# Tokens scaled before they are turned, a reordered program, and a drain cut into ten chunks

## What was changed

- Tokens are scaled where tokens lie on the partitions (GpSimd), then turned by TensorE and copied by ScalarE. The turned tokens xT and the spreading of the roots are gone; every group of tokens has a load of its own with no wait for a slot.
- The loop over kk becomes a written order per engine: a fill, a loop over g, and a drain.
- For the last three groups the third layer norm's root is a power on GpSimd, not Ln, Exp and a Newton step.
- The last part works in ten chunks (six of eight sequences, four of four). Gelu's table is loaded by hand before the first Gelu, Gelus and selections stand between the last groups' work, and three of the early additions go to GpSimd.
- The input and the output lie as (token, sequence, feature).

```diff
+CHUNKS = [(0, 8), (8, 16), (16, 24), (24, 32), (32, 40), (40, 48), (48, 52), (52, 56), (56, 60), (60, 64)]
+EARLY_CHUNKS = 6
...
             load_tokens(0)
+            load_context(0)
             load_mask()
-            load_turned(0)
             load_tokens(1)
+            load_tokens(2)
             load_bias()
-            load_turned(1)
+            load_tokens(6)
             store_mask()
-            load_context(0)
+            load_tokens(4)
+            load_tokens(3)
+            load_mask_rows(1)
+            load_mask_rows(2)
+            load_tokens(5)
+            load_context(1)
+            load_mask_rows(0)
             load_map()
-            load_mask_rows(0)
-            load_tokens(2)
-            load_context(1)
-            load_mask_rows(1)
-            load_turned(2)
-            for g in range(2, NG):
-                load_tokens(g + 1)
-                load_context(g)
-                load_mask_rows(g)
-                load_turned(g + 1)
-                if g == 2:
-                    load_rest()
-            for n in range(NG // 2):
-                sp.wait_ge(finished, n + 1)
-                sp.dma_start(out[n], result(n)).then_inc(stored, 16)
-            sp.wait_ge(stored, 16 * (NG // 2))
+            load_context(2)
+            load_mask_rows(3)
+            load_rest()
+            load_context(3)
+            for g in range(7, 16):
+                load_tokens(g)
+                load_context(g - 3)
+                load_mask_rows(g - 3)
+            load_context(13)
+            load_mask_rows(13)
+            load_context(14)
+            load_mask_rows(14)
+            load_context(15)
+            load_mask_rows(15)
+            store(0)
+            store(2)
+            store(3)
+            store(1)
+            store(4)
+            store(5)
+            store(8)
+            store(9)
+            store(7)
+            store(6)
+            sp.wait_ge(stored, 16 * len(CHUNKS))
...
-            def scale_turned(g):
-                if not has(g):
-                    return
-                pool.wait_ge(xT_loaded[g % UL], landed(g))
-                wait_group(pool, root_ready, g)
-                wait_slot(pool, h_done, g)
-                nc.gpsimd.tensor_tensor(flat(xTs[:, g % U]), flat(xT_in[:, g % UL]), flat(root_all[:, g % UL]),
-                                        ALU.mult).then_inc(xTs_ready, 1)
+            nc.gpsimd.memset(neg_half[:], -0.5).then_inc(filled, 1)
+
+            def cast_mask():
+                pool.wait_ge(mask_nat_loaded, 16)
+                nc.gpsimd.tensor_copy(mask_nat[:], mask_int[:]).then_inc(mask_cast, 1)
+
+            def scale1(g):
+
+                if not has(g):
+                    return
+                wait_root(pool, rstd_ready, g, LN1)
+                wait_slot(pool, xn1_turned, g)
+                nc.gpsimd.tensor_tensor(slot(xn1, g), rows(xs, g), stat(rstd, g, LN1).unsqueeze(2).broadcast_to([P, size(g), D]),
+                                        ALU.mult).then_inc(xn1_ready, 1)
...
+            def late_root(k):
+
+                g = k - TRAIL
+                if k == NG:
+                    pool.wait_ge(filled, 1)
+                wait_group(pool, bn3_done, g)
+                nc.gpsimd.tensor_scalar(spread[:, g, 0:size(g)], stat(bn, g, LN3)[:, :, 2], 1.0 / D, EPS, ALU.mult,
+                                        ALU.add).then_inc(late_spread, 1)
+                pool.wait_ge(late_spread, k - NG + 1)
+                nc.gpsimd.tensor_tensor(stat(rstd, g, LN3), spread[:, g, 0:size(g)], neg_half[:, 0:size(g)],
+                                        ALU.pow).then_inc(late_roots, 1)
+
+            def pool_add(c):
+                add_stream(pool, nc.gpsimd, c)
+
+            cast_mask()
+            scale1(0)
+            scale1(1)
+            add_bias(0)
+            scale1(2)
+            add_bias(1)
+            mask_context(0)
+            centre2(0)
+            scale1(3)
+            mask_context(1)
+            mask_context(2)
+            centre2(1)
+            add_bias(2)
+            mask_context(3)
+            add_bias(3)
+            scale1(4)
+            centre2(2)
+            scale1(5)
+            mask_context(4)
+            sum_x2(0)
+            centre2(3)
+            add_bias(4)
+            mask_context(5)
+            scale1(6)
+            add_bias(5)
+            sum_x2(1)
+            for g in range(7, 15):
+                centre2(g - 3)
+                add_bias(g - 1)
+                mask_context(g - 1)
+                sum_x2(g - 5)
+                scale1(g)
+            centre2(12)
+            add_bias(14)
+            scale1(15)
+            sum_x2(10)
+            centre2(13)
+            mask_context(14)
+            mask_context(15)
+            add_bias(15)
+            sum_x2(11)
+            centre2(14)
+            sum_x2(12)
+            centre2(15)
+            sum_x2(13)
+            late_root(16)
+            sum_x2(14)
+            keep(12)
+            late_root(17)
+            sum_x2(15)
+            keep(13)
+            late_root(18)
+            pool_add(1)
+            pool_add(3)
+            pool_add(5)
+            keep(14)
+            keep(15)
...
-            def copy_roots(g):
-                if not has(g):
-                    return
-                wait_group(act, roots_turned, g)
-                wait_slot(act, xTs_ready, g, UL)
-                nc.scalar.activation(flat(root_all[:, g % UL]), flat(h_ps[:]), ACT.Copy).then_inc(root_ready, 1)
+                nc.scalar.activation(rows(c_mapped, g)[:, :, 0:D], m_view[:, 0:size(g)], ACT.Copy).then_inc(mapped_ready, 1)
+
+            def copy_xn1(g):
+                if not has(g):
+                    return
+                wait_group(act, xn1_turned, g)
+                wait_slot(act, h_done, g)
+                nc.scalar.activation(slot(xn1T, g), h_ps[:, 0:size(g)], ACT.Copy).then_inc(xn1T_ready, 1)
...
+            def load_gelu():
+                nc.scalar.preload_act_table_set("gelu_apprx_tanh_and_others")
+
+            def gelu(c):
+                act.wait_ge(gate_ready, groups_to(c))
+                nc.scalar.activation(result(c), result(c), ACT.Gelu_apprx_tanh).then_inc(gelu_ready, 1)
+
...
+            for g in range(7, 15):
+                copy_x2(g - 7)
+                copy_x1(g - 3)
+                copy_probs(g - 4)
+                clip_attended(g - 5)
+                norm3(g - 6)
+                copy_gate(g - 7)
+                copy_mapped(g - 1)
+                exponentials(g - 3)
+                guess(g - 2)
+                copy_xn1(g)
...
+            load_gelu()
+            copy_probs(15)
+            clip_attended(14)
+            gelu(0)
+            copy_x2(12)
+            gelu(1)
+            norm3(13)
+            clip_attended(15)
+            gelu(2)
+            copy_gate(12)
+            gelu(3)
+            copy_x2(13)
+            norm3(14)
+            copy_gate(13)
+            gelu(4)
+            copy_x2(14)
+            norm3(15)
+            gelu(5)
+            copy_gate(14)
+            copy_x2(15)
+            gelu(6)
+            gelu(7)
+            copy_gate(15)
+            gelu(8)
+            gelu(9)
...
+            def late_shift(k):
+                g = k - TRAIL
+                dve.wait_ge(late_roots, k - NG + 1)
+                nc.vector.scalar_tensor_tensor(stat(shift, g, LN3), stat(bn, g, LN3)[:, :, 1], -1.0, stat(rstd, g, LN3), ALU.mult,
+                                               ALU.mult).then_inc(shift_ready, 1)
...
+            def select(c):
+
+                lo, hi = CHUNKS[c]
+                if c < EARLY_CHUNKS:
+                    dve.wait_ge(gelu_ready, c + 1)
+                    dve.wait_ge(drop_ready, 1)
                 else:
-                    dve.wait_ge(gelu_ready, pair + 1)
-                nc.vector.tensor_tensor(result(pair), result(pair), stream(pair), ALU.add).then_inc(finished if first else summed_here, 1)
-
-            for kk in range(FIRST, LAST + 1):
-                scale_attended(kk - 6)
-                if kk - 6 == NG - 1:
-                    rank(0, 0, 4)
-                newton(kk - 4)
-                scan(kk - 2)
-                if kk - 2 == 0:
-                    sum_bias()
-                    make_columns()
-                stats2(kk - 3)
-                maximum(kk - 4)
-                stats1(kk)
-                if kk - 0 == 0:
-                    invert_decay()
-                if kk - 0 == 1:
-                    scale_w_out()
-                    scan_bias()
-                stats3(kk - 6)
-                if kk - 6 == NG - 3:
-                    gather(0)
-                sum_x1(kk - 2)
-                invert(kk - 5)
-                if kk - 6 == NG:
-                    rank(0, 4, CHAIN)
-
+                    dve.wait_ge(summed[c], 1)
+                    dve.wait_ge(drop_ready, 2)
+                    dve.wait_ge(kept_ready, groups_to(c) - EARLY)
```

(302 more changed lines are left out.)

343 lines of the change are left out of this document (202 added, 141 removed).

## The computation

```python
x = x + recurrent(layernorm(x))   # h = x W_in^T + b_in; state = sigmoid(a)*state + b*h over the tokens; y W_out^T + b_out
x = x + attend(layernorm(x))      # scores = x ctx^T, softmax(scores * mask) * mask, weighted context, map_W, relu
x = x + block(layernorm(x))       # a router scores tokens; the best 96 of 128 go through gelu(x W_block), 32 stay as they are
```

## Baseline

| | |
|---|---|
| median of three runs | 189.13 us |
| the profiled execution: time / span | 188.6 us / 186.8 us |
| busy: TensorE, VectorE, ScalarE, GpSimd | 126.0, 146.3, 126.6, 102.5 us |
| 20 us to 30 us: TensorE, VectorE, ScalarE, GpSimd busy | 5.47, 9.08, 2.04, 6.50 us of 10 |
| 90 us to 110 us: the same four | 20.00, 19.52, 19.54, 16.73 us of 20 |
| 160 us to 170 us: the same four | 2.07, 8.07, 7.22, 0.00 us of 10 |
| granted TensorE clock, 0 to 140 us / 160 to 187 us | 1.00 / 0.50 of full speed |
| one Gelu over a pair of groups; one selection; one addition | 1.06, 1.31, 1.20 us |
| one multiplication of 128x512 on GpSimd | 1.27 us |
| one pass of a 128x512 copy on ScalarE | 0.59 us |

### Profiler output for the unedited kernel

One profiled execution on the slowest core, in us unless ns is written; L12 is line 12 of the kernel. 1 busy time (PEld: TensorE's weight loads), 2 busy tenths in 40 slices (PEclk: granted clock), 3 DMA queues, 4 the chain that ended last, 5 costly groups with the idle time before them and its releaser, 6 DMA issues.

```text
span 186.8 us, 3129 instructions
## 1 busy us (share of the span) xinstructions
PE 126.0 (67%) x936; PEld 110.4 (59%) x936; DVE 146.3 (78%) x381; ACT 126.6 (68%) x297; POOL 102.5 (55%) x97
## 2 busy tenths in 40 slices
PE   1205747799989999999999999997855236500000
PEld 1104426678888898998998998996744224400000
DVE  1500599989999999999999999997473954599990
ACT  3400214457999999999999999999996269591000
POOL 4005396768987987977977977954202732000000
PEclk9999999999999999999999999999999965555555
DMA  4866854653365255256253000000000000135737
GB/s 103 270 157 197 229 160 145 207 203 147 111 191 182 82 194 181 58 189 189 59 207 136 33 4 0 2 4 2 0 0 0 0 0 0 57 113 171 220 119 225
DMA packets 19288, 21.24 MB, mean 114 GB/s; under 512 B 2119, under 2 KB 15175, under 8 KB 19271
## 3 DMA queue, kind: packets, MB, share of 16 engines
q1 hardware_dynamic: 18695, 20.96, 36.0%
q10 hardware_dynamic: 576, 0.07, 0.3%
HBM read 16.71 MB, written 4.32 MB: 113 GB/s over the span
## 4 chain that ended last, share of the span: by engine, by line
PE 43%; DVE 25%; ACT 14%; DMA 7%; issue 7%; DVEq 1%; POOL 1%; SPq 0%; ACTq 0%; POOLq 0%
PE wide L856 7%; PE m_ps L829 6%; PE o_ps L818 6%; PE wide L872 5%; PE h_ps L808 5%; ACT xn L498 5%; PE s_ps L838 4%; DVE gate L692 3%; DMA mask_all<-masks 3%; PE h_ps L776 3%; DVE yT L591 3%; DVE att L608 2%; DVE rstd L582 2%; DVE refining L580 2%; DMA masks<-mask_nat 2%
## 5 line engine op out<-in xcount | busy, mean ns | idle before, releaser
L615 DVE BATCH_NORM_STATS2 bn<-xs 128x6 f32<-128x256 f32 x96 | 35.1, 417 | 4.9 <-DMA xs<-in_x 3.5
L393 POOL TENSOR_TENSOR xs<-att,xs 128x512 f32<-128x512 f32 x16 | 20.4, 1275 | 25.7 <-ACT att L506 25.7
L498 ACT ACTIVATE xn<-xs,shift,rstd 128x128 f32<-128x128 f32 x64 | 26.4, 483 | 5.3 <-DVE shift L584 5.2
L591 DVE TENSOR_TENSOR_SCAN yT<-decay_row,h_ps 128x512 f32<-128x512 f32 x16 | 19.4, 1213 | 11.0 <-PE h_ps L808 11.0
L367 POOL TENSOR_TENSOR c_masked<-cT_in,mask_all 128x480 f32<-128x480 f32 x16 | 19.3, 1206 | 15.5 <-DMA mask_all<-masks 10.5
L872 PEld LDWEIGHTS wide<-block_in,xn3T 128*128 128x128 f32 x128 | 17.9, 208 | 12.5 <-issue 4.7
L829 PE MATMUL m_ps<-mapWT,c_masked 128*120 128x128 f32 x128 | 17.7, 284 | 10.2 <-POOL c_masked L367 10.2
L469 ACT ACTIVATE probs<-s_ps,negmax,rstd 128x120 f32<-128x120 f32 x64 | 23.6, 454 | 0.3
L872 PE MATMUL wide<-block_in,xn3T 128*128 128x129 f32 x128 | 19.3, 299 | 6.0 <-ACT xn3T L485 3.0
L377 POOL TENSOR_TENSOR xs<-xs,bias 128x512 f32<-128x512 f32 x16 | 20.5, 1279 | 4.1 <-DVE bias L562 4.1
L829 PEld LDWEIGHTS m_ps<-mapWT,c_masked 128*120 128x120 f32 x128 | 16.0, 191 | 10.7 <-POOL c_masked L367 10.7
(11 more groups left out here) (71 smaller groups left out, 258.8 us busy)
## 6 DMA issues: line engine op xcount, KB each, us to landing
xs<-in_x SPq DMA_DIRECT2D x16, 256.0 KB, 3.1
xT_in<-in_xT SPq DMA_DIRECT2D x16, 256.0 KB, 2.8
out<-gate SPq DMA_DIRECT2D x8, 512.0 KB, 3.6
cT_in<-in_cT SPq DMA_DIRECT2D x16, 240.0 KB, 4.2
mask_all<-masks SPq DMA_DIRECT2D x16, 240.0 KB
masks<-mask_nat SPq DMA_DIRECT2D x1, 120.0 KB, 4.4
w_in_raw<-in_w_inT ACTq DMA_DIRECT2D x1, 64.0 KB, 3.1
w_outT<-in_w_outT SPq DMA_DIRECT2D x1, 64.0 KB, 4.1
```

Of the source, the lines that this page charges most:

```text
L498: last = nc.scalar.activation(xn3[:, g, j], xs[:, g, j], ACT.Identity, bias=stat(shift, g, LN3)[:, j:j + 1], scale=stat(rstd, g, LN3)[:, j ...
L591: nc.vector.tensor_tensor_scan(flat(yT[:, g % U]), flat(decay_row[:]), flat(h_ps[:]), 0.0, ALU.mult, ALU.add).then_inc(y_ready, 1)
L615: last = nc.vector.bn_stats(pair, xs[:, g, j:j + 2].rearrange("p j d -> p d j"))
```

## Forecast, written ahead of the run

It took TensorE to set the pace between fill and drain, 7.05 us per group, unchanged. Gains of 10 (fill), 3 (drain) and 11 us (tail) sum to -24, giving 165; 3 us added for stretched VectorE instructions makes 168, range 160 to 178.

## On the chip

The kernel now needs 8.1% less time.

The changed kernel takes 173.74 us (median of four runs, 172.81 to 175.71) against 189.02 us (also of four); the ratio is 0.919 with a 95% interval of 0.912 to 0.926. The profiled execution has a span of 171.0 us against 186.8.

What follows compares the result with a forecast made beforehand.

Steps and rivals of the forecast that it cites:

- the two places of the gain: The stretches before and behind the steady loop: fill, gain 10 us; drain with the tail behind it, gains 3 and 11 us.
- the steady loop: Between fill and drain: TensorE sets the pace, one group of four sequences in 7.05 us, and this stage keeps its length.
- Tail: From the last gate copy (162.33 us) to the span's end (186.8): 24.5 us become 13 us, gain 11 us.
- Fill: Before the steady loop: group 0's scaling no longer waits behind the mask product, its scan starts near 11 to 12; gain 10 us.
- the end of the fill: Where the steady loop begins: 56.7 us before, expected at 45 to 47, since VectorE has an estimated 39 us of work.
- the 16 loads of turned tokens: Load traffic: the turned tokens, 16 x 256 KB, are no longer loaded; no gain in us was given.
- Drain: From 113.11 us to the last gate copy at 162.33: ScalarE has close to 50 us of work; interleaved order may save 3 us.
- VectorE stretched under GpSimd's additions: Added to the sum: VectorE instructions run longer while GpSimd does additions, costing 3 us.

## Looking back

### Why the prediction was right, and where its terms were off

The prediction said 168 us with a range of 160 to 178; 173.7 us was measured. It had the two places of the gain right and the steady loop unchanged (7.05 us a period before and after), and it made the whole gain larger than it is: 21 us, where the spans differ by 15.8.

**The main cause of the outcome** is that the Gelus and selections and most additions of the first 48 sequences run inside the drain, not behind it: from the copy of the last group's scores to the end the kernel took 25.07 us before and takes 15.03 after. With only these put back to the end, this stretch took 27.98 us and the kernel 184.1 us, so 10.3 of the 15.3 us that the change gained are lost again. The second cause is the fill, which lost 6.89 us because the first scaling no longer stands behind the masks in GpSimd's order: with the mask product alone moved ahead of the scaling again the fill grew by 14.04 us and the kernel took 186.8 us (one run); with the masks also asked for early, so that they come as before the change, the same order cost 7.38 us of fill (one run) and left it 0.8 us short of what it was before the change.

**Tail, forecast -11 us, measured -10.0.** Right in mechanism and nearly in size.

**Fill, forecast -10 us, measured -6.9.** The first scan came at 11.03 us, as forecast (11 to 12). The term that was mis-sized is the end of the fill, put at 45 to 47 us by VectorE's 39 us of work; it is 49.67, and VectorE is busy for 35.5 us of that. So VectorE's amount of work was not what set it. The step left out the load queue: the change asks for seven groups of tokens early and for the mask rows of group 0 last of three, so the masks were there at 22.0 us, not 15.1, and VectorE idled for 6.10 us. After that TensorE had no gap from 28 us to the end of the fill. What this wait costs in the end is less than its length: with the mask rows of group 0 asked for first the fill was 48.38 us, and VectorE was busy for 21.04 of the 22 us from 28 us on, so VectorE's amount of work is the next limit, at a later time than forecast. Even these 1.3 us did not reach the end: TensorE's granted clock fell to 0.53 and 0.62 between 118 and 122 us, where it was 1.00 in the changed kernel, and the stretch behind the fill became 1.1 us longer.

The forecast told of the 16 loads of turned tokens that fall away but gave them no term. They have one: with these loads put back and nobody reading them, the masks came 4.0 us later (3.6 of it by a later issue of their load), the fill was 3.94 us longer and the kernel took 177.5 us. This and the order are not to be added up; both act through when the first groups' work can start.

**Drain, forecast -3 us, measured +1.1** (from the end of the fill to the last copy of scores). The step held that ScalarE has close to 50 us of work from 113.11 us to the last Gelu, which it put at 165.17 us, so that the order could save little. That is misread: the row of three Gelus breaks off where that view of the trace ended. In the kernel before seven Gelus stand there and end at 168.95 us:

```profile
162.23 6.72 ACT L510 ACTIVATE gate<-gate 128x1024 f32<-128x1024 f32 x7
```

and up to the end of the last copy of scores at 162.33 us ScalarE is busy for 39.25 of 49.22 us, so it was not full. With the early chunks put back to the end this stretch took 102.73 us, 2.4 less than before the change, near the 3 that the order was to save; the power on GpSimd is in these 2.4 us too, and the two were not separated. The early chunks cost 3.6 us. They lie on the path to the last group, as the changed kernel's timeline shows where the roots of the last group are made:

```profile
144.79 1.23 POOL L471 TENSOR_SCALAR spread<-bn 128x4 f32<-128x4 f32 x1
...
146.10 1.88 POOL L474 TENSOR_TENSOR rstd<-spread,neg_half 128x4 f32<-128x4 f32 x1
...
147.95 2.17 POOL L304 TENSOR_TENSOR gate<-gate,xs 128x1024 f32<-128x1024 f32 x1
148.01 2.13 DVE L812 SCALAR_TENSOR_TENSOR shift<-bn,rstd 128x4 f32<-128x4 f32 x1 [0.91 <-POOL rstd L474]
...
150.17 1.65 ACT L628 ACTIVATE xn<-xs,shift,rstd 128x128 f32<-128x128 f32 x4 [1.83 <-DVE shift L812]
```

and, with the early chunks put back to the end, the same three steps:

```profile
144.01 0.20 POOL L471 TENSOR_SCALAR spread<-bn 128x4 f32<-128x4 f32 x1
144.29 1.02 POOL L474 TENSOR_TENSOR rstd<-spread,neg_half 128x4 f32<-128x4 f32 x1
...
145.34 0.16 DVE L812 SCALAR_TENSOR_TENSOR shift<-bn,rstd 128x4 f32<-128x4 f32 x1 [2.84 <-POOL rstd L474]
```

Beside selections and additions the three steps take 5.24 us (1.23 + 1.88 + 2.13), without them 1.38. How far the 3.6 us are these steps, and how far the Gelus on ScalarE or a granted clock that fell earlier (0.50 from 140 to 150 us, with the early chunks put back 0.84, before the change 1.00), no run separates. So the exchange is 3.6 us ahead of the last copy of scores for 12.95 behind it.

**VectorE stretched under GpSimd's additions, forecast +3 us.** The stretching is there: a gathering of scores that takes 0.16 us alone took 2.15 beside an addition on GpSimd. As a cost of moving these additions it came to nothing: with the three additions back on VectorE the kernel took 173.0 us, the same within the interval, since VectorE then does them itself. The stretching seen on the path is the one just shown, on the root of the last group, with its power on GpSimd. That the added 3 us brought the forecast nearer to the measured time is therefore in part luck.

Whether Ln, Exp and a Newton step would be better or worse than the power for the last three groups was not tried by itself; the power's part in the gain stays open. It needs no Ln and no Exp behind the load of Gelu's table, and the changed kernel depends on that in its order.

### What to carry to other kernels

Work that can be done per part and that stands behind the last result (selections, residual additions, an activation with another table) belongs into the idle slots of the drain, even if it makes the drain a few microseconds longer: what counts is what must still follow the last value. In a fixed order of instructions, whatever waits for a slow load (here masks that are cast, stored and loaded back) holds up all behind it; put work that doesn't need it first, and then look at the load queue, since the loads asked for earlier decide when the slow one lands. When a wait is removed, ask which engine's amount of work is the next limit before its whole length is counted as gain.

### What the runs showed of the hardware

- Instructions of VectorE and GpSimd that run side by side stretch one another, short ones to many times their own length: a 128x4 product with two operands in SBUF took 0.16 us alone and 1.22 or 2.13 beside GpSimd; on GpSimd a 128x512 addition took 1.28 us alone and 1.89 beside selections. The 16 maxima over scores, which read PSUM alone, took 0.64 to 0.67 us throughout. The Trainium skill, "SBUF — State Buffer", section "Who interferes with whom", says that a VectorE instruction with two inputs in SBUF contends with a GpSimd instruction that reads SBUF, that whichever issues first has the shared ports for its whole instruction while the other is blocked, and that a tensor_reduce never contends on trn2. By that rule, the trace agrees: the product of 2.13 us started at 148.01 us, 0.06 us behind a GpSimd addition, and ended at 150.14 us, where the addition ended at 150.12, and the maxima kept their length.
- A power of 128x4 numbers took 1.02 us on GpSimd, five times the 0.20 us of a multiplication and addition of the same shape on that engine.
- A load's place in the queue decided when it was there: the 240 KB of mask rows of group 0, issued at 11.1 us behind seven groups of tokens and two other sets of mask rows, let the product start only at 22.0 us; asked for ahead of those two sets they let it start at 16.35 us without a wait.
- TensorE's granted clock fell within the drain in some runs and cost as much as a small change gains: with the mask rows of group 0 asked for first the clock was 0.53 from 118 to 120 us and 0.62 from 120 to 122 us, and a step with sixteen products and two sets of turns took 4.05 us; in the changed kernel it took 2.87 us at 1.00. TensorE had stood still for 2.18 us before it in the first and for 2.17 in the second, and why the clock fell in the first only is not shown.
